# Four reorderings in an eight-core gated attention and mixture-of-experts block: the router's split on GpSimd, one low part earlier, one gate product earlier, the last outputs by tile pairs

## The chip, the cores and the metric

The kernel runs as one program on the 8 NeuronCores of a Trainium2 chip. Every core has its own eighth of the batch and a copy of all the weights, and the cores do not talk to each other. The metric is the time of an execution in microseconds of device time, which the slowest core sets. Of the kernel before there are three timed runs, 176.5, 176.72 and 177.25 us (median 176.72), and one profiled execution.

## The reference

A block of a Flamingo-like decoder on x of shape (64, 64, 256) and a context of the same shape, all float32:

```
x = x + tanh(g_xattn) * gamma * attention(layernorm(x), ctx, ctx)
x = x + tanh(g_ffn)   * moe(layernorm(x))

attention(q, k, v):                # per batch: 64 channels x 256 positions, 8 heads of 8 channels
    qk  = einsum('bhdq,bhdl->bhql', q, k) / sqrt(8)
    out = einsum('bhql,bhdl->bhdq', softmax(qk), v)

moe(x):                            # x as 4096 rows of 256
    logits = x @ gate_w.T          # 32 experts, the 8 largest kept, softmax over these
    g, u   = einsum over w_gate_proj, w_up_proj        # 96 inner columns per expert
    h      = silu(g) * u * masked_weights              # for all 32 experts
    out    = einsum('tei,ehi->th', h, w_down_proj)
```

Each core computes 8 batches: 512 rows (tokens) of 256 positions, in 4 tiles of 128 rows.

## The kernel before

The kernel is written engine by engine: five instruction streams in a fixed order, with semaphores between them. Nothing schedules it; an instruction that waits holds everything behind it on its engine. Float32 products keep their precision by being split: a number is rounded to the shorter float32 form that TensorE multiplies fast ("high", `w_hi`, `xh`, `hh`, first columns of `r_hl`), the rest is a second number of that form ("low"), and a product is three matmuls: high by high, low by high, high by low.

**Attention.** The 4 tiles have 4 steps of 4 heads each, 16 steps in all. In iteration `it` of the loop TensorE computes the scores of step it + 2 (`scores`, L867), the transposed scores of step it (L879), and the value sums of step it − 1 (`sums`, L925); VectorE takes the row maxima of step it + 2 (`maxima`, L649, four an iteration), ScalarE the exponentials of step it (L525). Every product goes through three banks of PSUM in turn, so the score after next needs the maximum before it. Every second step the sums are turned (L933) and divided (`rec`, `on`, L654 and L661), every fourth a tile of 128 attended rows is turned (L939), added to x (`residual`, L670), and its moments are taken. GpSimd makes the reciprocal deviation and the normalised tokens `fxn` of the tile (tiles 0 and 1; VectorE does it for tiles 2 and 3); TensorE turns them (`turn_tokens`, L945), ScalarE writes the high part `xh` from PSUM and VectorE the low part `xl` (L688). As the turned tokens and the sums share bank 7, the sums of that iteration wait for `xl` (`bank7_read`).

**Router.** The router's 64 columns are split once into `r_hl`, by VectorE at the end of iteration 2 (`gates_and_router`, L744 and L746, followed by the factor `gx`, L749). `route` (L954) multiplies the tokens of a tile with it, from iteration 9 on.

**Experts.** The 96 inner columns of the 32 experts are 24 chunks of 128 rows (4 inner columns of each expert). Chunks 0 to 5 are done in 12 "units" of half the tokens, since the second half of the tokens comes out of the attention late; chunks 6 to 23 whole (`whole_chunk`). A unit or chunk is a gate product and an up product (L971); ScalarE takes silu, VectorE multiplies (`su`, `hf`), ScalarE writes the high hidden part `hh` (in the memory of `ks`), VectorE the low one `hl` (in the memory of `qs`, L756). `down` (L1011) multiplies the hidden part of a chunk with its output weights, 12 matmuls for 4 tiles, and adds into two banks. The list `OUTPUTS` says whose outputs follow chunks 6 to 8; after that, chunk c is followed by the outputs of chunk c − `LAG`. After the last chunk come the outputs that are left. VectorE then adds x (`y`, L844) tile by tile, and each tile goes out by one DMA, on SP's queue (tiles 0 and 2) or ScalarE's (1 and 3).

**Weights.** SP's queue brings a chunk of 384 KB into one of 8 places; high and low parts of the first 8 chunks are made by GpSimd (L431, L435) in between the work of the attention, later high parts by ScalarE and low parts by GpSimd.

The code between attention and experts is written out by hand: units 0 to 2 are put between the last steps' products, `turn_weights` (L963) turns the routing weights of a half of the tokens, and `turn_attended(TILES - 1)` (L939) the last attended tile.

Of the kernel before, what the change touches and what calls it, by code (L numbers as in the profile page):

```python
# [41 lines left out]
LAG = 3  # L42
# [13 lines left out]
def flamingo_block(nc, qk_stack, k_stack, v_cols, x_rows, w_all, eye_marks, router, gates, out_rows):  # L56
    with ExitStack() as ctx:
# [208 lines left out]
        OUTPUTS = {6: (0, 1), 7: (2, 3), 8: (4, 5)}  # L266
# [97 lines left out]
        def _(pool):  # L364
# [52 lines left out]

            def token_deviation(t):
                pool.wait_ge(mvf_done, t + 1)
                pool.tensor_scalar(mvf[:, t, 1:2], mvf[:, t, 1:2], EPS, None, ALU.add).then_inc(vepsf_done, 1)  # L420
                pool.wait_ge(vepsf_done, t + 1)
                pool.tensor_tensor(rstdf[:, t:t + 1], mvf[:, t, 1:2], half[:], ALU.pow).then_inc(rstdf_done, 1)
# [51 lines left out]
            low_queries(3)  # L474
            for it in range(0, STEPS):
                if tile_at(it, ATTENDED) is not None:
                    token_deviation(tile_at(it, ATTENDED))
                    if tile_at(it, ATTENDED) < 2:
                        normalise_tokens(tile_at(it, ATTENDED))
                if it < 2 * WEIGHT_RING:  # L480
                    (weights_lo if it % 2 else weights_hi)(it // 2)
# [138 lines left out]
        def _(dve):  # L620
# [121 lines left out]
            def gates_and_router():  # L742
                dve.wait_ge(gates_in, 32)
                dve.tensor_copy(r_hl[:, :, 0, :], router_sb[:]).then_inc(rhi_done, 1)  # L744
                dve.wait_ge(rhi_done, 1)
                dve.tensor_tensor(r_hl[:, :, 1, :], router_sb[:], f32(r_hl[:, :, 0, :]), ALU.subtract)\  # L746
                    .then_inc(rlo_done, 1)
                dve.wait_ge(th_done, 1)
                dve.tensor_tensor(gx[:], th[:, 0:1], g3[:, 2:3], ALU.mult).then_inc(gx_done, 1)  # L749
# [34 lines left out]
            for it in range(FIRST, STEPS - 2):  # L784
                for j in range(JOBS):
# [11 lines left out]
                    if j == 1 and tile_at(it, TURNED_TOKENS) is not None:  # L797
                        low_tokens(tile_at(it, TURNED_TOKENS))
                if it == 2:
                    gates_and_router()  # L800
# [41 lines left out]
            for t in range(TILES):  # L842
                dve.wait_ge(down_done, TILES // 2 * (CHUNKS - 1) + t // 2 + 1)
# [4 lines left out]
        def _(pe):  # L848
# [156 lines left out]
            def down(c):  # L1005
# [3 lines left out]
                for t in range(TILES):  # L1009
# [48 lines left out]
            turn_weights(0)  # L1058
            turn_attended(TILES - 1)
            unit(2)  # L1060
# [17 lines left out]
            for c in range(CHUNKS - LAG, CHUNKS):  # L1078
                down(c)
# [56 lines left out]
```

## Time and profile before

| what | value |
|---|---|
| timed runs, median of 3 | 176.72 us (176.5 to 177.25) |
| profiled execution | 177.59 us |
| spans of its 8 cores | 173.8 to 175.3 us, the slowest is core 5 |
| TensorE busy on core 5 | 164.2 us (94%) |
| VectorE busy on core 5 | 138.6 us (79%) |
| ScalarE busy on core 5 | 99.6 us (57%) |
| GpSimd busy on core 5 | 83.4 us (48%) |

A span reaches from a core's first to its last instruction; the execution has 2.29 us more than the longest span. Busy shares are means over a program of two halves: up to about 70 us attention, with all engines in turn; behind that the experts, in which TensorE is hardly ever idle. Where an engine waits, the row of the instruction behind the wait names the wait and what ended it in square brackets.

### The profile page before, as it was taken

The numbers are of one execution on the slowest core, as the hardware profiler recorded it, in microseconds if no ns is written. First come the engines' busy times: TensorE is split into PE (matmuls) and PEld (weight loads), VectorE is DVE, ScalarE is ACT, GpSimd is POOL, SyncE is SP. The second block draws the span as 40 slices with busy tenths as digits, with TensorE's granted clock in tenths as the row PEclk, the third lists the DMA queues.
The fourth block names the chain that finished last, engine by engine and source line by source line (L and its number), as shares of the span: only waits on it lengthen the run. The fifth ranks groups of instructions, "written<-read, shape, count | busy, mean of one in ns | idle before, by whom it ended". The sixth has DMA issues, their size and how long they took to land.

```text
span 174.8 us, 3668 instructions; the slowest of 8 cores (173.8 to 175.3 us)
## 1 busy us (share of the span) xinstructions
PE 165.8 (95%) x1340; PEld 135.5 (78%) x1340; DVE 137.6 (79%) x245; ACT 99.6 (57%) x197; POOL 82.9 (47%) x87
## 2 busy tenths in 40 slices
PE   7999999999999999899999999999999999999990
PEld 7867465655654766899998898888888888888890
DVE  6589889999899883776897676888888888888442
ACT  4557699989889876375458214444444444443210
POOL 6489999989159070100005344554545454545000
PEclk9999789999999999999999999999999999999998
DMA  5794778999602302000000611232220000000003
GB/s 139 169 247 158 218 251 284 307 390 303 214 4 67 116 2 90 4 0 2 4 0 0 180 28 66 90 90 90 94 90 0 0 0 6 2 0 0 0 0 120
DMA packets 10353, 16.71 MB, mean 96 GB/s; under 512 B 1504, under 2 KB 6880, under 8 KB 10336
## 3 DMA queue, kind: packets, MB, share of 16 engines
q1 hardware_dynamic: 9616, 15.97, 30.0%
q10 hardware_dynamic: 720, 0.53, 0.9%
q8 instruction: 10, 0.16, 0.4%
q14 instruction: 7, 0.06, 0.1%
HBM read 13.60 MB, written 0.52 MB: 81 GB/s over the span
## 4 chain that ended last, share of the span: by engine, by line
PE 72%; DVE 17%; DMA 3%; issue 2%; ACT 2%; POOL 1%; SPq 1%; DVEq 0%; ACTq 0%; POOLq 0%
PE bank L971 39%; PE bank L1011 19%; DVE mt L649 12%; PE bank L925 5%; DMA su<-in_qk_stack 3%; PE bank L879 3%; PE bank L933 1%; PE bank L867 1%; PE bank L900 1%; DVE on L661 1%; PE bank L851 1%; PE bank L954 1%; ACT summed L532 1%; DVE y L844 1%; ACT pr L525 1%
## 5 line engine op out<-in xcount | busy, mean ns | idle before, releaser
L435 POOL TENSOR_TENSOR w_lo<-ws,w_hi 128x768 fp32r<-128x768 f32 x24 | 48.3, 2015 | 53.4 <-ACT w_hi L546 52.7
L649 DVE TENSOR_REDUCE mt<-bank 128x2 fp32r<-128x512 f32 x64 | 40.8, 682 | 3.1 <-PE bank L867 2.6
L971 PE MATMUL bank<-xh,w_hi 128*128 128x512 f32 (+1 forms) x120 | 42.6, 355 | 0.0
L971 PE MATMUL bank<-xl,w_hi 128*128 128x512 f32 (+1 forms) x120 | 41.8, 348 | 0.0
L971 PE MATMUL bank<-xh,w_lo 128*128 128x512 f32 (+1 forms) x120 | 41.7, 348 | 0.0
L556 ACT ACTIVATE sl<-bank 128x512 f32<-128x512 f32 (+1 forms) x30 | 15.1, 512 | 39.7 <-PE bank L971 39.7
L525 ACT ACTIVATE pr<-bank 128x512 f32<-128x512 f32 x64 | 35.1, 598 | 3.9 <-PE bank L879 3.3
L772 DVE TENSOR_TENSOR hf<-su,wb 128x512 f32<-128x512 f32 (+1 forms) x30 | 37.1, 1241 | 0.1
L764 DVE TENSOR_TENSOR su<-sl,bank 128x512 f32<-128x512 f32 (+1 forms) x30 | 17.3, 578 | 16.7 <-issue 8.4
L1011 PE MATMUL bank<-w_lo,ks 128*128 128x256 f32 x96 | 26.9, 280 | 0.0
L1011 PE MATMUL bank<-w_hi,qs 128*128 128x256 f32 x96 | 26.9, 280 | 0.0
L1011 PE MATMUL bank<-w_hi,ks 128*128 128x256 f32 x96 | 26.9, 280 | 0.0
L971 PEld LDWEIGHTS bank<-xh,w_hi 128*128 128x128 f32 x120 | 22.6, 188 | 3.2 <-issue 0.8
L971 PEld LDWEIGHTS bank<-xh,w_lo 128*128 128x128 f32 x120 | 22.6, 188 | 3.1
L756 DVE TENSOR_TENSOR qs<-hf,ks 128x512 fp32r<-128x512 f32 (+1 forms) x30 | 22.2, 744 | 3.0 <-ACT ks L563 1.9
L971 PEld LDWEIGHTS bank<-xl,w_hi 128*128 128x128 f32 x120 | 22.6, 188 | 2.2
L563 ACT CAST ks<-hf 128x512 fp32r<-128x512 f32 (+1 forms) x30 | 15.9, 534 | 11.9 <-DVE hf L772 11.9
L867 PE MATMUL bank<-ks,qs 32*128 32x256 f32 x128 | 18.9, 337 | 1.2 <-DVE mt L649 0.8
L925 PE MATMUL bank<-pr,vals 128*32 128x256 f32 x256 | 18.0, 401 | 0.9 <-DVE xl L688 0.9
L1011 PEld LDWEIGHTS bank<-w_hi,ks 128*128 128x128 f32 x96 | 18.1, 188 | 0.8
L1011 PEld LDWEIGHTS bank<-w_hi,qs 128*128 128x128 f32 x96 | 18.0, 188 | 0.8
L1011 PEld LDWEIGHTS bank<-w_lo,ks 128*128 128x128 f32 x96 | 18.1, 188 | 0.0
(97 smaller groups left out, 215.1 us busy)
## 6 DMA issues: line engine op xcount, KB each, us to landing
ws<-in_w_all SPq DMA_DIRECT2D x24, 384.0 KB, 3.5
vals<-in_v_cols SPq DMA_DIRECT2D x3, 512.0 KB, 6.1
ks<-k_hi SPq DMA_DIRECT2D x6, 128.0 KB, 3.8
qs<-q_hi SPq DMA_DIRECT2D x6, 128.0 KB, 2.9
su<-in_qk_stack SPq DMA_DIRECT2D x4, 128.0 KB, 4.8
xin<-in_x_rows SPq DMA_DIRECT2D x4, 128.0 KB, 5.5
knat<-in_k_stack SPq DMA_DIRECT2D x3, 128.0 KB, 5.9
vals<-in_v_cols SPq DMA_DIRECT2D x1, 384.0 KB, 6.3
```

The source lines that it names most:

```text
L435: pool.tensor_tensor(w_lo[:, c % WEIGHT_RING, :], ws[:, c % STAGE_RING, :], f32(w_hi[:, c % WEIGHT_RING, :]), ALU.subtract).then_inc(w_lo_ ...
L525: act.activation(pr[:, s % SCORE_RING, TURNED[p]], st_ps[n % BANKS], ACT.Exp, scale=SCALE)\
L556: act.activation(sl[:, place_of(n)], gate_ps(n), ACT.Silu).then_inc(sl_done, 1)
L563: act.copy(hh[:, c % H_RING, tokens_of(n)], hf[:, place_of(n)]).then_inc(hh_done, 1)
L649: dve.tensor_reduce(mt2[:, s % SCORE_RING, :, row], s_ps[(JOBS * s + j) % BANKS], AX_X, ALU.max, negate=True).then_inc(max_done, 1)
L756: dve.tensor_tensor(hl[:, c % H_RING, tokens_of(n)], hf[:, place_of(n)], f32(hh[:, c % H_RING, tokens_of(n)]), ALU.subtract).then_inc(hl_d ...
L764: dve.tensor_tensor(su[:, place_of(n)], sl[:, place_of(n)], up_ps(n), ALU.mult).then_inc(su_done, 1)
L772: dve.tensor_tensor(hf[:, place_of(n)], su[:, place_of(n)], wb[:, tokens_of(n)], ALU.mult).then_inc(hf_done, 1)
L867: last = pe.matmul(s_ps[m % BANKS][:, a, :], qs[rows_of(j), s, a * P:(a + 1) * P], ks[rows_of(j), s, :], start=True, stop=True)
L925: last = pe.matmul(pv_ps[QUAD * j:QUAD * (j + 1), :], vals[:, t, a, s % GROUPS * JOBS + j, :], pr[:, s % SCORE_RING, j, a, :], start=(a == ...
L971: last = pe.matmul(ps, w[:, r, col], x[:, k, tokens], start=(k == 0 and w is w_hi and x is xh), stop=(k == KT - 1 and w is w_lo))
L1011: last = pe.matmul(acc[t // 2][:, t % 2, :], h[:, c % H_RING, t * P:(t + 1) * P], w[:, r, DOWN:DOWN + L], start=(c == 0 and t % 2 == 0 and ...
```

## The change

Four things move; the arithmetic is the same.

1. The router's split (a cast and a subtraction) goes from VectorE, at the end of iteration 2, to GpSimd, behind the low queries of tile 3 and ahead of the first weights. `gx` stays on VectorE.
2. `low_tokens` of tiles 0 and 1 is issued after the first maximum of its iteration in place of the second.
3. `unit_gate(2)` is issued ahead of `turn_attended(TILES - 1)`, `unit_up(2)` stays behind it.
4. `LAG` is 4 in place of 3 (chunk 8 is followed by one chunk's outputs in place of two), and the outputs of the last four chunks are ordered by tile pairs: tiles 0 and 1 of chunks 20 to 23, then tiles 2 and 3. `y` waits for the counts that belong to this order.

```diff
-LAG = 3
+LAG = 4
...
-        OUTPUTS = {6: (0, 1), 7: (2, 3), 8: (4, 5)}
+        OUTPUTS = {6: (0, 1), 7: (2, 3), 8: (4,)}
...
+            def high_router():
+                pool.wait_ge(gates_in, 32)
+                pool.tensor_copy(r_hl[:, :, 0, :], router_sb[:]).then_inc(rhi_done, 1)
+
+            def low_router():
+                pool.wait_ge(rhi_done, 1)
+                pool.tensor_tensor(r_hl[:, :, 1, :], router_sb[:], f32(r_hl[:, :, 0, :]), ALU.subtract)\
+                    .then_inc(rlo_done, 1)
...
             low_queries(3)
+            high_router()
+            low_router()
             for it in range(0, STEPS):
...
-            def gates_and_router():
-                dve.wait_ge(gates_in, 32)
-                dve.tensor_copy(r_hl[:, :, 0, :], router_sb[:]).then_inc(rhi_done, 1)
-                dve.wait_ge(rhi_done, 1)
-                dve.tensor_tensor(r_hl[:, :, 1, :], router_sb[:], f32(r_hl[:, :, 0, :]), ALU.subtract)\
-                    .then_inc(rlo_done, 1)
+            def attention_gate():
                 dve.wait_ge(th_done, 1)
                 dve.tensor_tensor(gx[:], th[:, 0:1], g3[:, 2:3], ALU.mult).then_inc(gx_done, 1)
...
-                    if j == 1 and tile_at(it, TURNED_TOKENS) is not None:
+                    if j == 0 and tile_at(it, TURNED_TOKENS) is not None:
                         low_tokens(tile_at(it, TURNED_TOKENS))
...
-                dve.wait_ge(down_done, TILES // 2 * (CHUNKS - 1) + t // 2 + 1)
+                dve.wait_ge(down_done, TILES // 2 * (CHUNKS - LAG) + LAG * (t // 2 + 1))
...
-            def down(c):
+            def down(c, tiles=range(TILES)):
                 pe.wait_ge(hh_done, c + HALVES + 1)
                 pe.wait_ge(hl_done, c + HALVES + 1)
                 r = c % WEIGHT_RING
-                for t in range(TILES):
+                for t in tiles:
...
             turn_weights(0)
+            unit_gate(2)
             turn_attended(TILES - 1)
-            unit(2)
+            unit_up(2)
...
-            for c in range(CHUNKS - LAG, CHUNKS):
-                down(c)
+            for tiles in ((0, 1), (2, 3)):
+                for c in range(CHUNKS - LAG, CHUNKS):
+                    down(c, tiles)
```

On VectorE the router's place is behind the four maxima of iteration 2 (L649, three of the banks in turn); before:

```order
L649 TENSOR_REDUCE mt2<-bank0 128x2
L649 TENSOR_REDUCE mt2<-bank1 128x2
L744 CAST r_hl<-router_sb 128x2x32
L746 TENSOR_TENSOR r_hl<-router_sb,r_hl 128x2x32
L749 TENSOR_TENSOR gx<-th,g3 128x1
L649 TENSOR_REDUCE mt2<-bank2 128x2
L654 RECIPROCAL rec<-bank7 128x16
```

and the same stretch of VectorE now (L660 are the maxima, the lines moved by 11):

```order
L660 TENSOR_REDUCE mt2<-bank0 128x2
L660 TENSOR_REDUCE mt2<-bank1 128x2
L755 TENSOR_TENSOR gx<-th,g3 128x1
L660 TENSOR_REDUCE mt2<-bank2 128x2
L665 RECIPROCAL rec<-bank7 128x16
```

Only `gx` is left between the maxima of iterations 2 and 3. On GpSimd, tile 3's low queries (L415) are followed by chunk 0's weights before:

```order
L410 TENSOR_TENSOR k_lo<-knat,k_hi 128x256
L406 CAST q_hi<-xn 128x256
L415 TENSOR_TENSOR q_lo<-xn,q_hi 128x256
L431 CAST w_hi<-ws 128x768
L435 TENSOR_TENSOR w_lo<-ws,w_hi 128x768
```

and the router's pair stands between the two now:

```order
L406 CAST q_hi<-xn 128x256
L415 TENSOR_TENSOR q_lo<-xn,q_hi 128x256
L420 CAST r_hl<-router_sb 128x2x32
L424 TENSOR_TENSOR r_hl<-router_sb,r_hl 128x2x32
L440 CAST w_hi<-ws 128x768
L444 TENSOR_TENSOR w_lo<-ws,w_hi 128x768
```

All weights of the first 8 chunks and the four tiles' deviations follow behind the pair on GpSimd. On VectorE, iteration 8 (the maxima of step 10, and tile 0's low part), before:

```order
L649 TENSOR_REDUCE mt2<-bank0 128x2
L649 TENSOR_REDUCE mt2<-bank1 128x2
L649 TENSOR_REDUCE mt2<-bank2 128x2
L688 TENSOR_TENSOR xl<-bank7,xh 128x2x128
L649 TENSOR_REDUCE mt2<-bank0 128x2
```

and now:

```order
L660 TENSOR_REDUCE mt2<-bank0 128x2
L660 TENSOR_REDUCE mt2<-bank1 128x2
L699 TENSOR_TENSOR xl<-bank7,xh 128x2x128
L660 TENSOR_REDUCE mt2<-bank2 128x2
L660 TENSOR_REDUCE mt2<-bank0 128x2
```

The low part has changed places with the maximum ahead of it.

## Rows read from the trace of the kernel before

**Rows 1.** Spans and mean granted clock of two of the eight cores
```profile
core 4: 174.8 us, clock 0.986
core 5: 175.3 us, clock 1.000
```

**Rows 2.** Core 5, TensorE's waits: releaser, total us, times, longest
```profile
PE bank L867 <- DVE mt L649: 1.4, 3, 0.8
PE bank L925 <- DVE xl L688: 0.9, 2, 0.4
```

**Rows 3.** Core 5, VectorE timeline (start us, length us, instruction, idle before it): the router
```profile
24.73 1.28 DVE L744 CAST r_hl<-router_sb 128x64 fp32r<-128x64 f32 x1
26.31 0.17 DVE L749 TENSOR_TENSOR gx<-th,g 128x1 f32<-128x1 f32 x1
26.41 0.68 DVE L649 TENSOR_REDUCE mt<-bank 128x2 fp32r<-128x512 f32 x1
```

**Rows 4.** Core 4, timeline of VectorE: the same place
```profile
25.02 0.20 DVE L744 CAST r_hl<-router_sb 128x64 fp32r<-128x64 f32 x1
25.64 0.68 DVE L649 TENSOR_REDUCE mt<-bank 128x2 fp32r<-128x512 f32 x1
```

**Rows 5.** Core 5, timeline of GpSimd: memset, queries, weights, tile 0
```profile
25.01 0.96 POOL L469 MEMSET qs<- 128x1024 f32 x1
26.30 1.23 POOL L397 TENSOR_SCALAR xn<-xin,mv,rstd 128x256 f32<-128x256 f32 x1
...
35.59 1.83 POOL L435 TENSOR_TENSOR w_lo<-ws,w_hi 128x768 fp32r<-128x768 f32 x1
37.43 0.23 POOL L420 TENSOR_SCALAR mvf<-mvf 128x1 f32<-128x1 f32 x1
38.42 1.24 POOL L426 TENSOR_SCALAR fxn<-x,mvf,rstdf 128x256 f32<-128x256 f32 x1
```

**Rows 6.** GpSimd by line and form: count, busy us, mean ns, idle before
```profile
L415 POOL TENSOR_TENSOR q_lo<-xn,q_hi 128x256 fp32r<-128x256 f32 x3 | 2.2, 733 | 0.2
L452 POOL CAST ident<-consts 128x128 fp32r<-128x128 f32 x1 | 0.3, 289 | 0.0
L382 POOL TENSOR_TENSOR shift<-minus,rstd 128x2 f32<-128x2 f32 x1 | 0.2, 195 | 0.1
```

**Rows 7.** Core 5, timeline of three engines: tile 0's tokens
```profile
41.38 0.44 PE L945 MATMUL bank<-consts,fxn 128*128 128x128 f32 x2
41.85 0.37 ACT L536 CAST xh<-bank 128x256 fp32r<-128x256 f32 x1
42.62 0.41 DVE L688 TENSOR_TENSOR xl<-bank,xh 128x256 fp32r<-128x256 f32 x1
43.09 1.07 PE L925 MATMUL bank<-pr,vals 128*32 128x256 f32 x16 [0.43 <-DVE xl L688]
```

**Rows 8.** Core 5, timeline: the hole before unit 2, and its consequence
```profile
70.56 0.38 PE L963 MATMUL bank<-consts,wx 128*128 128x128 f32 x2
71.49 0.44 PE L939 MATMUL bank<-consts,on 128*128 128x128 f32 x2 [0.55 <-DVE on L661]
74.14 0.41 DVE L682 TENSOR_SCALAR fxn<-x,mvf,rstdf 128x256 f32<-128x256 f32 x1 [0.36 <-POOL rstdf L422]
74.99 0.38 PE L945 MATMUL bank<-consts,fxn 128*128 128x128 f32 x2
```

**Rows 9.** Core 5, the end: chain piece, timeline of two engines, landing
```profile
165.72 4.94 PE bank L1011 x42
...
168.40 0.69 DVE L756 TENSOR_TENSOR qs<-hf,ks 128x512 fp32r<-128x512 f32 x1 [0.69 <-ACT ks L563]
170.69 1.66 DVE L844 SCALAR_TENSOR_TENSOR y<-bank,th,x 128x256 f32<-128x256 f32 x4 [1.60 <-PE bank L1011]
...
169.79 0.28 PE L1011 MATMUL bank<-w_hi,ks 128*128 128x256 f32 x1
...
DMA to landing us min/median/max: 2.5/2.5/2.7
```

More of the change, by code:

```diff
@@ L796, in _ @@
                         token_moments(tile_at(it, ATTENDED))
-                    if j == 1 and tile_at(it, TURNED_TOKENS) is not None:
+                    if j == 0 and tile_at(it, TURNED_TOKENS) is not None:
                         low_tokens(tile_at(it, TURNED_TOKENS))
                 if it == 2:
-                    gates_and_router()
+                    attention_gate()
             residual(TILES - 2)
```

## The prediction

> **What bounds the kernel now.** I read the cores first, then TensorE's list of waits, then the timelines of VectorE, GpSimd and TensorE around each edited place. The cores [rows 1] stand for two kinds: core 5 is the slowest of the profiled execution, 175.3 us at a granted clock of 1.000; core 4 has 174.8 us at 0.986, so for a small part of it the lower of the clock's two levels was granted. TensorE's list of waits on core 5 [rows 2] is short: 1.4 us behind VectorE's maxima (0.8 of it once), 0.9 in two waits of 0.4 behind `xl`, and 0.55 once behind `on` [rows 8]. The last of these in time, at 71.49, is followed by no other; from there to the last product TensorE itself is the bound, and whatever is won before 71.49 is kept to the end, as long as no new wait arises. Before it, VectorE and TensorE release each other in every iteration, so a stall of VectorE is a stall of the whole.
>
> **The router (VectorE to GpSimd).** On core 5 VectorE's cast of the router starts at 24.73 and takes 1.28 us for 64 columns; the maximum behind the pair and `gx` starts at 26.41 [rows 3]. On core 4 the same cast takes 0.20 and the next maximum starts 0.62 us after it [rows 4]. The difference stands in GpSimd's timeline: its memset runs from 25.01 to 25.97 [rows 5], and core 5's cast ends at 26.01, just behind it; core 4 came there after its own memset. The Trainium skill ("SBUF — State Buffer", Who interferes with whom) says that VectorE's casts in a two-port mode and GpSimd block each other for a whole instruction; this row agrees.
>
> What goes: 26.41 − 24.73 = 1.68 us on core 5, of which `gx` keeps 0.17: at most 1.5. At least it is the 0.8 that TensorE waited there. I take 1.2, the middle, as the next maximum also has to wait for its scores. On core 4 at most 0.62 − 0.15 = 0.5 goes, at least 0; I take 0.2, the nearer to 0, as its TensorE was late itself.
>
> What comes: two operations on GpSimd behind the last low queries, before the first weights. GpSimd has no row for 64 columns; the nearest [rows 6] are a cast of 128 columns, 0.29, a subtraction of 256, 0.73, and one of 2, 0.20. Linear between them: 0.24 + 0.33 = 0.57; bounds 0.4 and 1.0. The first to feel it is tile 0's deviation: on core 5 GpSimd begins it at 37.43, right behind weights that end at 35.59 + 1.83 = 37.42 [rows 5], so GpSimd is the late one there. Tile 0's normalised tokens end at 38.42 + 1.24 = 39.66, so now at 40.23. TensorE turned them at 41.38 [rows 7]; with 1.2 won it arrives at 40.18 and waits about 0.1 (semaphore included): I charge 0.1, bounds 0 and 0.5. On core 4, with only 0.2 won, most of the 41.38 − 39.66 = 1.7 us that core 5 had before is left to take the 0.57, and I charge nothing. Queued behind on GpSimd is chunk 3's weight pair, which TensorE needs only behind the hole at 71.49; SP's queue waits for nothing that moved, since the low keys and queries stay ahead of the pair.
>
> **The low part of the tokens, one maximum sooner (tiles 0 and 1).** TensorE waits 0.43 us before the sums of that iteration, until `xl` is written [rows 7]. `xl` needs ScalarE's `xh`, which ends at 41.85 + 0.37 = 42.22. VectorE, one maximum (0.6) earlier, is free at about 42.0, waits to 42.26, ends at 42.65, and the sums start at about 42.7 in place of 43.09. That is the upper bound, 0.4. But the maxima behind `xl` now come 0.6 later (the first) and 0.25 (the others), and TensorE's next scores need their banks. Following these forward, TensorE regains 0.26 in the next iteration; the lower bound is 0. Twice 0.26 is 0.5, bounds 0 and 0.8. If `xh` comes late, the stall is VectorE's, with three maxima of the same iteration behind it.
>
> **Unit 2's gate in the hole.** TensorE waits 0.55 us before it turns the last attended tile at 71.49, after turning weights at 70.56 [rows 8]. Six products at 4.94 / 42 = 0.118 each [rows 9] are 0.71, so the hole is filled and the turn comes about 0.05 later. Behind it hangs the last tile's chain: residual, moments, GpSimd's deviation, `fxn`, which ends at 74.14 + 0.41 = 74.55, now 74.6. TensorE turned `fxn` at 74.99, with 0.44 to spare; now it gets there 0.65 earlier, at 74.34, and waits for `fxn` until 74.65. So 0.34 stays of 0.65; bounds 0 and 0.65. What follows (routing, the second half's weights) hangs on that turn and moves with it.
>
> **The last outputs.** One lag more puts chunks 9 to 23 twelve products (1.41 us) earlier, with as many output products left for the end; the sum of TensorE's work is unchanged, and the weights' chain keeps its order. At the end two things change. First, chunk 23's output products are wanted after 30 others instead of 36: at 169.79 − 6 × 0.118 = 169.08, and VectorE's low hidden part ends at 168.40 + 0.69 = 169.09 [rows 9]. With the semaphore that is a new wait of 0.07. Second, tiles 0 and 1 are out early, but the last two rows still wait for the last product: it ends at about 171.36, so the two `y` run from 171.40 to 172.27, against the end of the four at 170.69 + 1.66 = 172.35. That wins 0.08. The transfers land in 2.5 us each, at most 2.7; with two in flight in place of four the last may win 0.1. In all 0.1, bounds −0.1 and 0.35. The Trainium skill ("DMA: Bandwidth & Descriptors", Anatomy of one DMA) puts most of a transfer's fixed 2 us into its completion; the 2.5 us here is of that kind, and by that rule the last transfer would win nothing.
>
> **The sum.** Core 5: 1.2 − 0.1 + 0.5 + 0.34 + 0.1 = 2.04, so 173.26. Core 4: 0.2 + 0.5 + 0.34 + 0.1 = 1.14, so 173.66. The slowest core sets the time: 173.66 against 175.3, a gain of 1.64. The profiled execution took 177.59 us, 2.29 more than its span and 0.87 more than the median of 176.72; taking the gain off the median gives 175.1. All low bounds together would give core 4 a loss of 0.1, all high ones 2.3 (core 5 3.3).
>
> **Rivals.**
> (a) `gx`, which multiplies two small tiles of SBUF and now runs under GpSimd's memset, is held until that ends, as the cast was. Then core 5 goes on at about 26.1, wins 0.3 instead of 1.2 and has no wait for tokens: 1.24 in all, 174.06, which is then the slowest; gain 1.24, time 175.5. For it: the cast's 1.28. Against it: `gx` took 0.17 at 26.31 although GpSimd had begun an operation of 1.23 at 26.30 [rows 5], and a product with two inputs is another form than the cast; no row shows one under a memset. The Trainium skill (the section named above) says that such a form is blocked only by a GpSimd instruction that reads SBUF, which a memset doesn't: by that rule, no hold.
> (b) The earlier `xl` only moves the wait: what the sums win, the following scores lose behind late maxima. Core 4 then wins 0.64 (174.16), core 5 1.54 (173.76): gain 1.14, time 175.6. For it: VectorE is as full as TensorE there. Against it: the 0.26 above already follows just these maxima.
> (c) Slower: GpSimd's pair takes far longer than its width says, tile 0's tokens come late, and VectorE, whose queue now has `xl` ahead of three maxima, stalls with TensorE. It decides from a pair of 2.6 us on: core 5's wait is the pair less 0.47, and it eats 2.14 there. At 3.6 us core 5 is 1 us slower: 177.7. For it: GpSimd's 1.24 us for 256 columns in one form of row [rows 5]. Against it: casts and subtractions of more columns take 0.29 and 0.73.
>
> **How the numbers follow.** What a measurement of this kernel can tell from no change is about 0.5%, 0.88 us: faster is below 175.84, slower above 177.6. Forecast 0.62, (a) 0.12, (b) 0.18, (c) 0.04, and 0.04 for several terms at their low bounds. Where (b) meets a small term at the hole, core 4 wins under 0.88; that half of (b), a quarter of (a) and some of the rest and of the forecast's low end make 0.18 for no change; 0.78 for faster; 0.04 for slower. The range: 174.2 holds core 5's and core 4's upper terms, 176.2 holds (a), (b) and a gain of 0.5.
>
> **What will show it.** After: VectorE's row of maxima without a break near 25; the 0.8 wait gone on cores like 5; GpSimd's pair about 0.6 long; TensorE's two waits for `xl` under 0.1, with a new small one for VectorE's maxima; the hole at `on` under 0.1 and a wait of about 0.3 at the last turned tokens; about 0.1 before chunk 23's outputs; `y` in two pairs. The prediction is wrong if `gx` takes over 0.5, if VectorE's wait for `xh` is over 0.5, if waits appear in the chunks after 90 us, or if the slowest core has neither of the two kinds' gains.

## The result: 0.96% faster, and one of the four parts gives nothing

The changed kernel took 175.53 us (median of 15 runs, 174.64 to 178.31); the kernel before, run beside it, 177.25 us (15 runs). The ratio is 0.9904, with a 95% interval of 0.9881 to 0.9927. Ratios, and all means over executions below, leave out executions in which a whole die ran longer at a lower clock and those more than 1.5% above the fastest of the same kernel (two of the fifteen here, 178.12 and 178.31), while counts of cores with a mean clock under 0.984 leave out the first kind alone.

The profiled execution took 175.57 us. Its cores show the same two kinds as before [rows 1]: some at full clock through all their products, some that were granted the lower level for a few microseconds. Two of its eight cores (in this and all rows below, PE is TensorE, PEld its weight loads, DVE VectorE, ACT ScalarE, POOL GpSimd and SP SyncE, which here issues transfers):

```profile
core 0: 172.8 us, clock 0.999
core 4: 173.7 us, clock 0.990
```

Core 4 is the slowest, level with core 3; the slowest before was core 5, at full clock. TensorE's list of waits on core 0 (releaser, total us, times, longest):

```profile
PE bank L873 <- DVE mt L660: 0.6, 2, 0.3
...
PE bank L951 <- POOL fxn L435: 0.2, 1, 0.2
PE bank L951 <- DVE fxn L693: 0.2, 1, 0.2
```

Of [rows 2] the long wait for a maximum (0.8) and both waits for `xl` (0.4 each) are gone, and so is the 0.55 behind `on` [rows 8]. Two short ones stand there now: 0.2 for GpSimd's normalised tokens of tile 0, and 0.2 for VectorE's of tile 3.

**Where the time came from, by stages.** TensorE passes the same landmarks in every version, so their distances tell what each part of the change won. A to E are starts of TensorE's instructions in the timeline of a core: A, the first turned results (L939 in the changed kernel); B, the first turned tokens (L951); C, the second; D, the first turned weights (L969); E, the second; F, the end of the last product; G, the end of the span. The figures are medians over the cores whose mean clock was at least 0.994; A to B is also given for the others, in brackets.

| kernel | A to B (others) | B to C | C to D | D to E | E to F | F to G |
|---|---|---|---|---|---|---|
| before | 16.35 (15.34) | 12.99 | 16.19 | 9.49 | 91.35 | 3.77 |
| changed | 15.34 (15.10) | 12.68 | 15.89 | 9.15 | 91.64 | 3.49 |
| difference | −1.01 (−0.24) | −0.31 | −0.30 | −0.34 | +0.29 | −0.28 |

The router stands in A to B, the two earlier low parts behind B and behind C, unit 2's gate in D to E, the outputs in the last two. The first four add up to 1.96 us on a core at full clock; the outputs' +0.29 and −0.28 cancel. The spans below gained less than 1.96, for two reasons that the traces show: the cast was not held for the whole 1.0 us on every core at full clock (see "Was it the memset?"), and the time ahead of A, which the change leaves alone, is anything from 23.7 to 25.0 us on the five cores at full clock before.

**By spans.** Over all executions of the comparisons, the cores with a mean clock of at least 0.994 took 173.78 us before (463 spans, standard error 0.03) and 172.01 after (71 spans, 0.07); the others 174.55 and 173.16. The longest span of an execution was 175.19 before and 173.46 after on average: 1.73 us less. It was a span of the second kind in 59 of 86 executions before, and in 12 of 13 after.

**The places.** VectorE on core 0 of the changed kernel, at the router's old place, and GpSimd there (start us, length us, instruction, idle before it):

```profile
24.15 0.15 DVE L755 TENSOR_TENSOR gx<-th,g 128x1 f32<-128x1 f32 x1
24.49 0.69 DVE L660 TENSOR_REDUCE mt<-bank 128x2 fp32r<-128x512 f32 x1 [0.19 <-PE bank L873]
```

```profile
23.57 0.95 POOL L366 MEMSET ks<- 128x1024 f32 x1
24.46 0.95 POOL L478 MEMSET qs<- 128x1024 f32 x1
...
28.77 0.24 POOL L420 CAST r_hl<-router_sb 128x64 fp32r<-128x64 f32 x1
29.08 0.32 POOL L424 TENSOR_TENSOR r_hl<-router_sb,r_hl 128x64 fp32r<-128x64 f32 x1
29.35 0.83 POOL L440 CAST w_hi<-ws 128x768 fp32r<-128x768 f32 x1
```

`gx` takes 0.15 us in the middle of GpSimd's two memsets, where the cast took 1.28 [rows 3], and the maximum behind it now waits 0.19 for its scores. GpSimd's pair takes 0.24 and 0.32. Tile 0's tokens, TensorE and VectorE on the same core:

```profile
39.79 0.41 PE L951 MATMUL bank<-consts,fxn 128*128 128x128 f32 x2 [0.21 <-POOL fxn L435]
...
41.12 1.07 PE L931 MATMUL bank<-pr,vals 128*32 128x256 f32 x16
```

```profile
40.64 0.42 DVE L699 TENSOR_TENSOR xl<-bank,xh 128x256 fp32r<-128x256 f32 x1 [0.37 <-ACT xh L547]
```

From the turned tokens to the sums it is 41.12 − 39.79 = 1.33 us, where it was 43.09 − 41.38 = 1.71 [rows 7], and the sums have no wait of their own in brackets. VectorE is there early and waits 0.37 for ScalarE's `xh`. The hole before unit 2's up product, TensorE:

```profile
68.34 0.38 PE L969 MATMUL bank<-consts,wx 128*128 128x128 f32 x2
...
69.27 0.44 PE L945 MATMUL bank<-consts,on 128*128 128x128 f32 x2
...
72.48 0.41 PE L951 MATMUL bank<-consts,fxn 128*128 128x128 f32 x2 [0.20 <-DVE fxn L693]
```

From `wx` to `on` it is 0.93 us as before, 71.49 − 70.56 [rows 8], but now with six products in it and without a wait. And the end, TensorE, VectorE and the chain of waits on core 0:

```profile
165.10 0.28 PE L1017 MATMUL bank<-w_lo,ks 128*128 128x256 f32 x1
165.33 0.36 PE L1017 MATMUL bank<-w_hi,ks 128*128 128x256 f32 x1
165.53 0.28 PE L1017 MATMUL bank<-w_hi,qs 128*128 128x256 f32 x1
165.65 0.28 PE L1017 MATMUL bank<-w_lo,ks 128*128 128x256 f32 x1
```

```profile
164.50 0.69 DVE L762 TENSOR_TENSOR qs<-hf,ks 128x512 fp32r<-128x512 f32 x1 [0.69 <-ACT ks L574]
166.33 0.88 DVE L850 SCALAR_TENSOR_TENSOR y<-bank,th,x 128x256 f32<-128x256 f32 x2 [1.14 <-PE bank L1017]
169.21 0.88 DVE L850 SCALAR_TENSOR_TENSOR y<-bank,th,x 128x256 f32<-128x256 f32 x2 [2.00 <-PE bank L1017]
```

```profile
161.82 7.36 PE bank L1017 x60
```

The low hidden part of chunk 23 ends at 164.50 + 0.69 = 165.19, and its first product starts at 165.33. From the product before it that is 0.23 us, and to the next one 0.20, where 0.118 is the pace [rows 9]: together 0.19 us. The 60 products take 7.36 us; at the 4.94 / 42 of before they would take 7.06.

### The profile page after: what moved, and what is told of

Same layout as the page of the kernel before. It is cut to its first block, busy times and chain, and to the rows that moved or that the text cites. A ratio compares the mean times of both kernels' runs of the same rounds, so it can differ in the third digit from the quotient of the medians.

```text
span 173.7 us, 3672 instructions; the slowest of 8 cores (171.5 to 173.7 us)
## 1 busy us (share of the span) xinstructions
PE 166.1 (96%) x1340; PEld 136.0 (78%) x1340; DVE 137.5 (79%) x243; ACT 99.7 (57%) x197; POOL 84.3 (49%) x89
## 4 chain that ended last, share of the span: by engine, by line
PE 78%; DVE 10%; DMA 3%; ACT 3%; issue 2%; POOL 2%; ACTq 1%; DVEq 0%; POOLq 0%
PE bank L977 38%; PE bank L1017 20%; PE bank L931 6%; DVE mt L660 6%; PE bank L885 4%; DMA sl<-in_qk_stack 3%; PE bank L873 2%; PE bank L939 2%; PE bank L906 2%; ACT pr L536 1%; PE bank L857 1%; DVE x L681 1%; DVE st L686 1%; PE bank L960 1%; PE bank L909 1%
## 5 line engine op out<-in xcount | busy, mean ns | idle before, releaser
L444 POOL TENSOR_TENSOR w_lo<-ws,w_hi 128x768 fp32r<-128x768 f32 x24 | 49.2, 2051 | 50.8 <-ACT w_hi L557 50.1
L660 DVE TENSOR_REDUCE mt<-bank 128x2 fp32r<-128x512 f32 x64 | 40.8, 681 | 2.5 <-PE bank L873 1.9
L778 DVE TENSOR_TENSOR hf<-su,wb 128x512 f32<-128x512 f32 (+1 forms) x30 | 40.5, 1351 | 0.1
L762 DVE TENSOR_TENSOR qs<-hf,ks 128x512 fp32r<-128x512 f32 (+1 forms) x30 | 18.9, 634 | 3.0 <-ACT ks L574 1.9
```

Of the source, the lines that this page charges most:

```text
L444: pool.tensor_tensor(w_lo[:, c % WEIGHT_RING, :], ws[:, c % STAGE_RING, :], f32(w_hi[:, c % WEIGHT_RING, :]), ALU.subtract).then_inc(w_lo_ ...
L660: dve.tensor_reduce(mt2[:, s % SCORE_RING, :, row], s_ps[(JOBS * s + j) % BANKS], AX_X, ALU.max, negate=True).then_inc(max_done, 1)
L762: dve.tensor_tensor(hl[:, c % H_RING, tokens_of(n)], hf[:, place_of(n)], f32(hh[:, c % H_RING, tokens_of(n)]), ALU.subtract).then_inc(hl_d ...
L778: dve.tensor_tensor(hf[:, place_of(n)], su[:, place_of(n)], wb[:, tokens_of(n)], ALU.mult).then_inc(hf_done, 1)
```

## Experiments

The theory is that of the prediction: the cast was held by GpSimd's memsets, the two waits for `xl` and the one for `on` were real stalls of TensorE, and the last outputs trade a new wait against a shorter tail. The rivals: the router's cast is slow by itself, the waits only move, or the outputs' loss has another cause than the wait. Each row of this table is a kernel's stages, as above, and the mean span of its cores at 0.994 or more with the standard error.

| kernel | A to B (others) | B to C | C to D | D to E | E to F | F to G | mean span |
|---|---|---|---|---|---|---|---|
| before | 16.35 (15.34) | 12.99 | 16.19 | 9.49 | 91.35 | 3.77 | 173.78 ± 0.03 |
| router alone | 15.29 (15.10) | 12.82 | 16.20 | 9.45 | 91.35 | 3.61 | 172.56 ± 0.05 |
| low parts alone | 16.34 (15.41) | 12.69 | 15.90 | 9.45 | 91.35 | 3.69 | 173.28 ± 0.09 |
| gate alone | 16.37 (15.47) | 13.00 | 16.20 | 9.19 | 91.35 | 3.75 | 173.68 ± 0.10 |
| outputs alone | 16.37 (15.49) | 13.00 | 16.21 | 9.45 | 91.62 | 3.49 | 173.90 ± 0.08 |
| before, memsets earlier | 15.31 (15.66) | 13.00 | 16.20 | 9.46 | 91.35 | 3.64 | 173.10 ± 0.09 |
| changed (twice) | 15.30 (15.10) | 12.68 | 15.89 | 9.17 | 91.64 | 3.47 | 171.99 ± 0.06 |
| changed, memsets earlier | 15.10 (15.10) | 12.70 | 15.90 | 9.17 | 91.62 | 3.52 | 172.10 ± 0.07 |
| changed, without its outputs | 15.29 | 12.68 | 15.90 | 9.14 | 91.35 | 3.65 | 171.90 ± 0.07 |
| changed, chunk 23 later (twice) | 15.30 (15.09) | 12.68 | 15.90 | 9.17 | 91.42 | 3.46 | 171.76 ± 0.07 |
| the same, memsets apart | 15.10 (15.11) | 12.69 | 15.89 | 9.19 | 91.43 | 3.48 | 171.97 ± 0.07 |
| the same, memsets earlier, `y` by pairs | 15.10 (15.16) | 12.70 | 15.90 | 9.16 | 91.42 | 3.75 | 172.22 ± 0.06 |

**One part at a time.** Four kernels, each the kernel before with one part of the change and nothing else. The router alone:

```diff
             low_queries(3)
+            high_router()
+            low_router()
...
-                    gates_and_router()
+                    attention_gate()
```

> The kernel before with one edit alone: the router's split on GpSimd. My theory (the terms add, and this is the largest): VectorE's 1.28 us cast goes on cores that reach it during GpSimd's memset, such cores win 1.0 to 1.2 us less a wait of 0.1 to 0.2 for tile 0's normalised tokens, cores that reach it after the memset win 0.2; the slowest core wins 0.5 to 1.0, time 0.994 to 0.997 of before. The trace: TensorE's 0.8 wait behind a maximum gone, its two 0.4 waits for xl still there, 0.55 for on still there. Rival A (this is the whole gain): 0.990. Rival B (the stall only moves to another place of the same stretch): 0.999 to 1.001.

176.57 us against 177.26 (ratio 0.9981, interval 0.9939 to 1.0022). The low parts alone:

```diff
-                    if j == 1 and tile_at(it, TURNED_TOKENS) is not None:
+                    if j == 0 and tile_at(it, TURNED_TOKENS) is not None:
```

> The kernel before with one edit alone: the low part of tiles 0 and 1 one maximum sooner. My theory: 0.26 us each time, 0.5 in all, on every core, 0.997 of before; both waits of 0.4 gone from TensorE's list, 0.2 of stall on VectorE ahead of xl, VectorE's gap of 0.46 behind that iteration filled. Rival A (the full wait is won twice): 0.86 us, 0.995. Rival B (the late maxima give it all back): 1.000, with new waits of TensorE behind maxima of 0.3 to 0.4.

176.64 us (0.9983, 0.9951 to 1.0015). Unit 2's gate alone:

```diff
             turn_weights(0)
+            unit_gate(2)
             turn_attended(TILES - 1)
-            unit(2)
+            unit_up(2)
```

> The kernel before with one edit alone: unit 2's gate ahead of the last attended tile's turn. My theory: the 0.55 wait goes to under 0.1 and a new wait of 0.2 to 0.35 stands before the last turned tokens; 0.3 to 0.45 us won on every core, 0.998 of before. Rival A (no new wait): 0.65 us, 0.9963. Rival B (the later turn delays the last tile's whole chain by as much): 1.000.

176.91 us (0.9988, 0.9952 to 1.0023). The last outputs alone:

```diff
-LAG = 3
+LAG = 4
...
-            for c in range(CHUNKS - LAG, CHUNKS):
-                down(c)
+            for tiles in ((0, 1), (2, 3)):
+                for c in range(CHUNKS - LAG, CHUNKS):
+                    down(c, tiles)
```

> The kernel before with one edit alone: a lag of 4 and the last outputs by tile pairs. My theory: the last row still waits for the last product, so 0.0 to 0.2 us, ratio 0.999 to 1.000, and a wait of under 0.1 before chunk 23's outputs. Rival A (two outputs in flight at the end in place of four, and two instructions of y fewer behind the last product): 0.8 us, 0.9955. Rival B (chunks 9 to 23 come 1.4 us earlier and the weights are late for them): waits on TensorE behind weights after 100 us, slower.

177.22 us (1.0012, 0.9979 to 1.0045). None of the four intervals excludes no change, so the times alone settle nothing; the stages do. Each part moves its own stage and no other by more than 0.2 us, and by nearly the amount that the four together move it: the router 1.06 us, the low parts 0.30 and 0.29, the gate 0.30. The outputs add 0.27 on TensorE and take as much off the end, and the mean span is 0.12 us longer with them. The differences of mean spans (1.22, 0.50, 0.10 and −0.12) add up to 1.70 us, the whole change to 1.79; each has an error of about 0.1 us, so the gate's 0.10 does not speak against the 0.30 of its stage.

**Was it the memset?** The kernel before, its cast left on VectorE, with the two long memsets moved ahead of the first stacked keys, where GpSimd waits:

```diff
             deviation(1, 2)
+            ones(2)
+            ones(3)
             stacked_keys(1)
...
-            ones(2)
...
-            ones(3)
```

> The kernel before, with GpSimd's two long memsets (the ones of value tiles 2 and 3, 0.95 us each) moved ahead of its first stacked key tile, into a stretch in which it waits; VectorE keeps the router's cast and subtraction. Theory (the cast is slow because it is held under the memsets): the cast takes about 0.2 us on every core instead of 1.28 us on those that reach it during a memset, the stretch on TensorE from the first turned results to the first turned tokens falls from 16.35 to about 15.3 us there, as with the pair on GpSimd; cores that did not hit the memset change by less than 0.2 us. Rival (the cast and its wait for the router's transfer are slow by themselves, 1.28 us wherever it stands): the cast stays at 1.28 us and the stretch at 16.3 us. Time by the theory: 0.3 to 1.0 us below the kernel before, decided by the slowest core.

The stage behaved as the theory said: A to B is 15.31 where it was 16.35. On the others it is 15.66, 0.3 more than the median before, where less than 0.2 was expected. VectorE on core 1, and GpSimd there:

```profile
23.69 0.37 DVE L744 CAST r_hl<-router_sb 128x64 fp32r<-128x64 f32 x1
24.09 0.23 DVE L746 TENSOR_TENSOR r_hl<-router_sb,r_hl 128x64 fp32r<-128x64 f32 x1
```

```profile
23.07 0.40 POOL L402 CAST k_hi<-knat 128x256 fp32r<-128x256 f32 x1
23.46 1.23 POOL L397 TENSOR_SCALAR xn<-xin,mv,rstd 128x256 f32<-128x256 f32 x1
```

The cast takes 0.37 us, not 1.28: the memsets held it. That is not the 0.2 expected, as it now lies under GpSimd's normalisation; more on this below. On cores 4 and 7, of the second kind, it lies under GpSimd's low keys and takes 0.50 and 0.51, and these two have an A to B of 15.66 and 15.68: that is the missed part of the expectation.

The kernels that keep the cast and the memsets where they were show the same without an edit, as not all their cores at full clock reach the cast at the same point of the memsets. A to B follows the cast's length: 16.35 with 1.28 us (core 5 before), 16.09 with 1.02 and 15.91 with 0.83 (cores 2 and 0, low parts alone), and 15.34 with 0.38 (core 6, outputs alone), where it got in between the two memsets. VectorE and GpSimd on that core:

```profile
24.12 0.38 DVE L744 CAST r_hl<-router_sb 128x64 fp32r<-128x64 f32 x1
```

```profile
23.50 0.95 POOL L366 MEMSET ks<- 128x1024 f32 x1
24.39 1.00 POOL L469 MEMSET qs<- 128x1024 f32 x1
```

The time did not follow: 178.01 us, ratio 1.0037 (1.0002 to 1.0072), although its cores at full clock are 0.68 us faster than before. In each of the 11 executions that the means hold the slowest core was one with a lower clock, and those took 175.00 us, against 174.55 before: they had no hold to lose. Of its 96 spans 14 have a mean clock under 0.984, against 45 of 776 before.

The same move in the changed kernel:

> The changed kernel with the same two memsets moved ahead of the first stacked key tile. Theory (TensorE's 0.2 us wait for GpSimd's normalised tile of tokens, at the first turned tokens, comes from the pair on GpSimd queued behind the memsets): GpSimd is about 1.9 us earlier there, the wait goes, the stretch up to the first turned tokens falls by 0.1 to 0.2 us from 15.3 us on the cores without a dip of the clock, and the time stays within 0.2 us of the changed kernel's. Rival (that wait comes from the statistics that GpSimd is sent, not from its queue): the wait stays at 0.2 us and the stretch at 15.3 us. If the memsets delay the stacked keys instead, TensorE waits for a stacked tile at its start and the time rises by up to 1.9 us.

176.34 us, ratio 0.9926 (0.9895 to 0.9957) to the kernel before, 172.10 ± 0.07 in the mean span: no better than the changed kernel. TensorE's wait for GpSimd's tokens is gone and A to B is 15.10, so it did come from the queue behind the pair. But the 0.2 us won are lost ahead of A. From the first awaited scores to the third pair it is 12.14 − 8.76 = 3.38 us in TensorE's timeline on core 1, against 11.23 − 8.14 = 3.09 on that core of the changed kernel (over the cores at full clock the medians are 3.39 and 3.10; one of the five with the memsets earlier has 3.10):

```profile
8.76 0.50 PE L873 MATMUL bank<-ks,qs 32*128 32x256 f32 x4
...
10.09 0.74 PE L873 MATMUL bank<-ks,qs 32*128 32x256 f32 x4
...
12.14 0.50 PE L873 MATMUL bank<-ks,qs 32*128 32x256 f32 x4 [0.41 <-POOL qs L391]
```

The four scores at 10.09 take 0.74 instead of 0.50 and the wait for the stacked queries `qs` is 0.41 instead of 0.35: 1.84 us of memset do not fit into that wait.

**What did the outputs lose?** The changed kernel with the last outputs in another order, so that chunk 23 comes after 36 products as before, and still 18 products ahead of the end for tiles 0 and 1:

```diff
-            for tiles in ((0, 1), (2, 3)):
-                for c in range(CHUNKS - LAG, CHUNKS):
-                    down(c, tiles)
+            for c, tiles in ((20, (0, 1)), (21, (0, 1)), (22, (0, 1)), (20, (2, 3)),
+                             (23, (0, 1)), (21, (2, 3)), (22, (2, 3)), (23, (2, 3))):
+                down(c, tiles)
...
-                dve.wait_ge(down_done, TILES // 2 * (CHUNKS - LAG) + LAG * (t // 2 + 1))
+                dve.wait_ge(down_done, 45 if t < 2 else 48)
```

> The changed kernel with its last outputs in another order: tiles 0 and 1 of chunks 20 to 22, tiles 2 and 3 of chunk 20, then tiles 0 and 1 of chunk 23, then tiles 2 and 3 of chunks 21 to 23. Chunk 23 is asked for after 36 products as in the kernel before, not after 30, and tiles 0 and 1 are complete 18 products ahead of the end. Theory (the 0.28 us that TensorE lost at the end is the wait for chunk 23's low hidden part with the two slow products behind it): that stretch falls from 91.6 to about 91.35 us, the two products of 0.2 us and more are gone, the end of the kernel after the last product stays at about 3.5 us, and the time is 0.2 to 0.3 us below the changed kernel's. Rival (the loss comes from alternating banks or from products of two tiles only, at 0.120 us each instead of 0.1176): the stretch stays at 91.6 us, and the time is the changed kernel's within 0.1 us.

175.58 us, ratio 0.9894 (0.9854 to 0.9934). E to F is 91.42 us: 0.21 of the 0.28 come back with the wait, and the end F to G stays at 3.46. The rest, 0.07, stays too. The chain of waits on core 0 shows what it is:

```profile
160.95 7.13 PE bank L1017 x60
```

7.13 / 60 = 0.1188 us for a product, where the outputs by chunks have 4.94 / 42 = 0.1176 [rows 9]. So the rival (two tiles at a time are slower by themselves) holds for a quarter of the loss. The mean span is 171.76 ± 0.09, against 172.01 for the changed kernel.

The reverse of it, the changed kernel with the outputs as before (`LAG = 3`, by chunks):

> The changed kernel without its third part: the last outputs by chunks, three chunks behind, as in the kernel before. Theory (that part gives about 0.2 us in the tail and takes 0.28 us on TensorE): stretches 15.1 to 15.35, 12.70, 15.90 and 9.18 us as in the changed kernel, the one to the end of the last product 91.35 instead of 91.6 us, the end behind it 3.6 to 4.1 us instead of 3.4 to 3.7, and a time within 0.2 us of the changed kernel's. Rival (the prediction's 0.1 us gain): the time is 0.1 to 0.3 us above the changed kernel's. Second rival (the outputs cost net): 0.2 us or more below it.

175.56 us, 0.9922 (0.9885 to 0.9959); E to F is 91.35 again, the end 3.65, the mean span 171.90 ± 0.07. That is 0.1 us less than with the fourth part of the change, within the error: the outputs in the order of the change are worth nothing, and cost nothing that could be measured.

**Versions that were to beat both.** The new order, the memsets earlier, and the last sums `y` of two tiles in one instruction:

```diff
-            for t in range(TILES):
-                dve.wait_ge(down_done, ...)
-                dve.scalar_tensor_tensor(y[:, t, :], acc[t // 2][:, t % 2, :], th[:, 1:2], x1[:, t, :], ...)
+            for n in range(TILES // 2):
+                pair = slice(2 * n, 2 * n + 2)
+                dve.wait_ge(down_done, 45 if n == 0 else 48)
+                dve.scalar_tensor_tensor(y[:, pair, :], acc[n], th[:, 1:2], x1[:, pair, :], ...)
```

> The changed kernel with the memsets moved, the last outputs in the new order, and VectorE's last sums of x1 and the experts' outputs in two instructions of two tiles instead of four of one. Sum of the theory's terms: 0.0 to 0.2 us (memsets) + 0.2 to 0.3 us (order) + 0.1 to 0.2 us (one fixed cost of VectorE less in the tail, 0.88 us for two single tiles): 0.3 to 0.7 us below the changed kernel, 2.0 to 2.4 us below the kernel before. Rival (the end is bound by the landing of the last transfer, and the front by something else than these waits): no more than 0.1 us below the changed kernel.

This missed: 176.31 us, 0.9947 (0.9916 to 0.9978), mean span 172.22. F to G is 3.77, 0.3 longer than with single tiles. One instruction of 512 columns takes 0.75 us instead of 0.88 for two, but the first tile of the pair is now out at the end of it and not at its half, and the last two transfers start together. In the list of transfers of core 0 those of ScalarE's queue land in 2.5 us (columns: KB, median us to landing), where the order with single tiles has 2.2 (the last transfer alone, medians of eight cores: 2.47 and 2.10):

```profile
out_rows<-y ACTq DMA_DIRECT2D x2, 128.0 KB, 2.5
```

Then the new order with one memset ahead of the first stacked keys and one behind them:

```diff
             deviation(1, 2)
+            ones(2)
             stacked_keys(1)
+            ones(3)
```

> The changed kernel with the last outputs in the new order (chunk 23's after 36 products) and the two memsets moved apart: one ahead of GpSimd's first stacked key tile, into its wait of 2.12 us there, one behind that tile, into its wait of 1.25 us for the next statistics. Theory (moving both ahead of the stacked keys cost 0.2 to 0.3 us at the first products, since 1.84 us of memset do not fit into that wait beside the statistics around it; one of 0.95 us in each wait does): TensorE's stretch up to the first turned tokens is 15.10 us on the cores without a dip, from the first awaited keys to the third pair of scores it is 3.1 us as in the changed kernel and not 3.3 to 3.4, and the time is 0.1 to 0.3 us below that of the new order alone, so about 0.4 to 0.5 us below the changed kernel's, the fastest here. Rival (any memset ahead of the stacked keys pushes them): 3.3 us there, and the time equals that of the new order alone within 0.1 us.

From A on this is the best kernel: A to G takes 147.77 us on the cores at full clock (changed: 148.14, before: 150.14). Ahead of A the expectation missed and its rival held. On core 0 the first scores to the third pair take 12.01 − 8.92 = 3.09 us as in the changed kernel, but on the other seven cores 3.34 us and more. Core 4, at full clock, has 11.49 − 7.86 = 3.63 and waits 0.89 for `qs`:

```profile
11.49 0.50 PE L873 MATMUL bank<-ks,qs 32*128 32x256 f32 x4 [0.89 <-POOL qs L391]
```

So one memset in each wait does not fit there either, and the mean span of 171.97 is 0.2 above that of the new order alone. In time it is among the worse: 177.0 us, 0.9958 (0.9926 to 0.9989). The slowest core was one with a lower clock in all 9 executions that the means hold. Core 1 of the profiled one, stretch by stretch (us, PE, PEld, DVE, ACT, POOL busy with the number of instructions, the granted clock, the DMA share and GB/s):

```profile
7.00:9.00 2.00, 0.52 (x4) 0.52 (x4) 1.22 (x4) 1.73 (x4) 2.00 (x4) 1.00 1.06 343
9.00:11.00 2.00, 1.91 (x13) 1.26 (x12) 1.97 (x6) 0.51 (x1) 1.13 (x3) 1.00 0.80 194
11.00:13.00 2.00, 1.91 (x8) 1.69 (x9) 1.97 (x6) 0.76 (x2) 1.83 (x5) 0.53 0.74 230
13.00:15.00 2.00, 2.00 (x11) 1.55 (x10) 1.15 (x3) 1.66 (x4) 1.75 (x5) 0.50 0.13 44
15.00:17.00 2.00, 2.00 (x11) 1.59 (x10) 1.02 (x3) 0.57 (x2) 1.92 (x5) 0.50 0.38 129
17.00:19.00 2.00, 2.00 (x17) 1.69 (x16) 1.33 (x3) 0.82 (x3) 1.79 (x3) 0.76 0.05 11
```

From about 11 to 18 us the lower level, 1.2 GHz, was granted (0.50); ahead of that TensorE had been busy for 0.52 of 2 us, waiting 1.67 us for ScalarE's `part_q`, and then 1.91 of 2. Its first turned results come at 27.44 us, 3 us later than on core 2. Of this kernel's 96 spans 15 have a mean clock under 0.984, and 6 of 168 of the changed kernel. Whether the memsets near the start cause that is open: the changed kernel with both of them early has 5 of 80, the kernel before with both 14 of 96, the changed kernel without its outputs, whose start is untouched, 9 of 96.

**Side by side.** The changed kernel and the new order once more, on one chip.

> The changed kernel itself once more, on the same chip as the new order of the last outputs, for a direct comparison of the two. Theory (the cores with full clock gain 1.7 us, and how many cores have a long stretch at half clock is chance, 1 of 104 spans of the changed kernel against 27 of 600 of the kernel before): mean span of the cores with a mean clock of at least 0.994 at 172.0 us, ratio to the kernel before 0.990 to 0.994, a little less gain than the first time if long stretches at half clock come as often as in the kernel before. Rival (the changed kernel has fewer of them): ratio 0.990 or below again and no more than 1 span in 100 with a mean clock under 0.984.

The changed kernel: 0.9873 (0.9816 to 0.9931), mean span 171.90 ± 0.15. Both rest on three of its six executions. The other three took 177.59 us and more, each with one core under 0.984, so over all six the median is 176.65 us and 3 of 48 spans are under 0.984. So the rival, no more than 1 in 100, does not hold, and the 0.9873 flatters the kernel. The 1 of 104 that the expectation names leaves out two executions with two more such cores; both runs together have 6 of 168, and whether that is less than the 45 of 776 of the kernel before they cannot tell.

> The changed kernel with chunk 23's outputs after 36 products once more, with five rounds beside the changed kernel on the same chip. Theory: mean span of the cores with a mean clock of at least 0.994 0.2 to 0.3 us below the changed kernel's, as in the first run (171.76 against 172.01 us) and as the stretch to the last product says (91.42 against 91.64 us); the median time 0.1 to 0.4 us below, so the fastest version here. Rival: the mean spans of the two agree within 0.1 us.

The new order: 175.56 us, 0.9898 (0.9861 to 0.9934), mean span 171.76 ± 0.09. Both runs together give 171.99 ± 0.06 for the changed kernel and 171.76 ± 0.07 for the new order: 0.23 us less on the cores at full clock, which the stage E to F (0.22) confirms. On the others the two have 173.12 and 173.05, and the time can't tell them apart. The new order is the better kernel by its trace, not by a timed verdict.

## Why the prediction held, and where it did not

- **Two kinds of cores.** Core 5's kind was to gain 2.04 us, core 4's 1.14, with the second kind left as the slowest. Measured over all spans: 1.77 and 1.39, and the slowest core was of the second kind in 12 of 13 executions. The longest span fell by 1.73 us; 1.64 was forecast. That these two are so close is in part luck, as the first kind's term was 0.27 too large and the second kind's 0.25 too small. Taken off the profiled time that is 177.59 − 1.73 = 175.86; the prediction took it off the lower median of its three runs, and the 175.53 measured lies between that one's 175.1 and this.
- **The router.** 1.2 − 0.1 was taken for the first kind; the stage fell by 1.01 to 1.06, and by 1.25 once the new wait was gone. That wait is 0.2, not 0.1. The second kind won 0.24, as the 0.2 said. The memsets as the cause are shown, by moving them with the cast left in its place, and by the cores on which the cast met less of them.
- **GpSimd's pair.** 0.24 + 0.33 was drawn by a line between neighbouring sizes (the 0.24 needs one more row, the cast of 256 columns at 0.40); 0.24 + 0.32 stands in the trace. Rival (c), a pair of 2.6 us or more, fell with that.
- **`gx` and rival (a).** It runs in 0.15 us under the memset. The Trainium skill ("SBUF — State Buffer", Who interferes with whom) says that an instruction of VectorE with two inputs in SBUF contends with one of GpSimd that reads SBUF, not with one that only writes; the 0.15 agrees. Under GpSimd's normalisation, which reads, `gx` took 0.33 (core 2 of the changed kernel with the memsets earlier).
- **The low parts and rival (b).** 0.26 each; 0.30 and 0.29 stayed. The following scores did not pay for it: TensorE's longest wait for a maximum is 0.3. VectorE's wait for `xh` is 0.37, below the 0.5 that was named as the limit.
- **Unit 2's gate.** 0.34 of 0.65; the stage fell by 0.30 alone and by 0.32 to 0.34 in the whole change. The new wait for `fxn` is 0.20, where 0.3 was forecast.
- **The outputs: the step that failed.** "A new wait of 0.07" before chunk 23's products was mis-sized, and "the sum of TensorE's work is unchanged" is not so. E to F grew by 0.28. About 0.11 is the wait up to 165.33 (the product starts 0.14 behind the end of the low part, where the sum allowed 0.06), 0.08 the longer distance to the product behind it, and 0.07 to 0.1 the slightly slower pace of outputs taken two tiles at a time. The end won what was forecast, 0.18, or a little more (3.61 to 3.77 in the kernels with the old order, 3.46 to 3.52 in those with the new): the two `y` are done 0.91 us behind F in place of 0.99, and the last transfer lands in 2.09 to 2.13 us in place of 2.17 to 2.29 (medians of a trace's eight cores). So the term came out at −0.1 ± 0.1 in place of 0.1 (the spans of the outputs alone and of the changed kernel without them). The order with six more products ahead of chunk 23 gets 0.2 of it back.

## What to carry to other kernels

Where an instruction takes six times as long on some cores as on others, look for what the other engines do in that stretch, and move either of the two; here both moves freed the same 1.0 us. What a short wait on TensorE costs is better measured than assumed: one of 0.11 us cost 0.19 here, one of 0.21 no more than 0.20. When single edits are smaller than the scatter of the times, measure distances between landmarks on the engine that bounds the kernel: they repeat within a few hundredths where the medians scatter by half a microsecond.

## What of the hardware was unexpected

- **Not every instruction of GpSimd holds VectorE's cast.** Under the memsets it took 1.28 us, from 24.73 to 26.01, the end of the second one, though it had begun under the first: it was not let in between them. On core 6 of the outputs alone it was, and took 0.38; what decides that is open. GpSimd on core 5 of the kernel before:

```profile
24.12 0.95 POOL L366 MEMSET ks<- 128x1024 f32 x1
```

  Under a normalisation of 1.23 us (a TENSOR_SCALAR, which reads SBUF as well) it took 0.37 at 23.69 on core 1 with the memsets moved, and on core 4 of the kernel before 0.20 [rows 4], under this row of GpSimd's on core 4:

```profile
25.01 1.23 POOL L397 TENSOR_SCALAR xn<-xin,mv,rstd 128x256 f32<-128x256 f32 x1
```

  The Trainium skill (the section named above) says that the first of the two to issue has the shared pair for its whole instruction; the memsets agree, the normalisation does not, and the measurement decides.
- **A wait of 0.11 us cost 0.19.** The first product behind it is listed with 0.36 us instead of 0.28, and the second follows 0.20 later instead of 0.118. This is not so of every wait: without the 0.21 before tile 0's tokens, A to B was 0.20 shorter (15.30 to 15.10).
- **The slowest core is now set by the clock.** With the hold of 1.0 us gone, a core that is granted the lower level for some microseconds (in the traces kept, somewhere between 10 and 27 us) is 1.1 us behind one that is not (173.12 against 171.99); before, it was 0.8 behind (174.55 against 173.78), since the held cast cost the cores at full clock more. What brings the lower level on is open.
